# Mixture-of-experts block: the combining stage moved into the experts' loop

**Profile.** The page is one execution under the profiler, slowest core; times in us unless marked ns, Lnnn a source line. Parts: engine busy times, 40 slices in busy tenths (PEclk is TensorE's granted clock), DMA queues, the critical chain, the costliest instruction groups (busy, mean ns, idle before and its releaser), DMA issues. The chain is left out here.

```text
span 2263.9 us, 60188 instructions
## 1 busy us (share of the span) xinstructions
PE 1835.3 (81%) x24804; PEld 1264.4 (56%) x24804; DVE 1737.2 (77%) x2304; ACT 1351.9 (60%) x1944; POOL 879.7 (39%) x821
## 2 busy tenths in 40 slices
PE   1479999998989998998989999899962569999920
PEld 1257776666667666666766666677641135555500
DVE  4469999999889998999999899899974734443434
ACT  0357877777678777777877777787664413232300
POOL 0011552563364346336434733653252022221156
PEclk9889999999999999999999999999985589999965
DMA  2322322332333233223323322322202534444368
GB/s 84 103 79 50 107 75 61 91 102 74 72 98 91 61 90 103 72 78 89 98 59 86 107 76 77 89 80 57 64 29 97 169 103 145 145 142 149 126 202 267
DMA packets 151106, 223.23 MB, mean 99 GB/s; under 512 B 29744, under 2 KB 82992, under 8 KB 150832
## 3 DMA queue, kind: packets, MB, share of 16 engines
q1 hardware_dynamic: 135344, 175.28, 26.7%
q0 software_dynamic: 10880, 35.66, 5.5%
q10 hardware_dynamic: 4608, 8.39, 1.0%
HBM read 119.05 MB, written 60.83 MB: 79 GB/s over the span
## 5 line engine op out<-in xcount | busy, mean ns | idle before, releaser
L764 DVE TENSOR_TENSOR a_p_low<-a_p 128x1024 f16<-128x1024 f32 (+1 forms) x896 | 1095.4, 1245 | 135.7 <-ACT a_p L642 127.3
L642 ACT ACTIVATE a_p<-ps_s 128x1024 f32<-128x1024 f32 (+1 forms) x896 | 862.5, 967 | 382.8 <-PE ps_s L493 375.1
L493 PE MATMUL ps_s<-a_q_stack,a_k_stack 96*128 96x512 f16 (+1 forms) x1664 | 514.7, 384 | 80.7 <-DMA a_k_stack<-a_k_parts 58.2
L604 PE MATMUL ps_o<-a_v,a_p 128*128 128x65 f16 (+1 forms) x6656 | 447.6, 194 | 17.5 <-ACT a_o_sums L668 8.1
L604 PE MATMUL ps_o<-a_v,a_p_low 128*128 128x65 f16 (+1 forms) x6656 | 447.4, 194 | 0.0
L526 PEld LDWEIGHTS ps_p<-wkv,a_ctx 128*128 128x128 f16 x4992 | 330.3, 99 | 163.3 <-DVE a_v L779 56.4
L526 PE MATMUL ps_p<-wkv,a_ctx 128*128 128x128 f16 x4992 | 379.5, 222 | 42.0 <-DVE a_v L779 41.7
L604 PEld LDWEIGHTS ps_o<-a_v,a_p 128*128 128x128 bf16 (+1 forms) x6656 | 352.4, 98 | 98.3 <-DVE a_p_low L764 24.8
L510 PE MATMUL ps_p<-a_ctx,wkv 128*128 128x384 f16 (+2 forms) x1536 | 348.2, 337 | 37.3 <-DVE a_ctx L402 34.6
L604 PEld LDWEIGHTS ps_o<-a_v,a_p_low 128*128 128x128 f16 (+1 forms) x6656 | 317.9, 98 | 0.0
L510 PEld LDWEIGHTS ps_p<-a_ctx,wkv 128*128 128x128 f16 x1536 | 148.1, 98 | 185.0 <-DVE a_ctx L402 31.3
(11 more groups left out here) (219 smaller groups left out, 2041.0 us busy)
## 6 DMA issues: line engine op xcount, KB each, us to landing
a_k_stack<-a_k_parts SPq DMA_DIRECT2D x384, 80.0 KB, 2.1
d_ys<-f_y SPq DMA_DIRECT2D x72, 256.0 KB, 2.5
a_ctx_raw<-in_ctx_dram SPq DMA_DIRECT2D x64, 192.0 KB, 2.5
a_q_stack<-d_q_t SPq DMA_DIRECT2D x96, 128.0 KB, 3.5
a_xm<-in_x_dram SPq DMA_DIRECT2D x8, 1024.0 KB, 5.8
a_ctx_raw<-in_ctx_dram SPq DMA_DIRECT2D x32, 256.0 KB, 4.7
d_q_t<-a_q_parts SPq DMA_DIRECT2D x32, 256.0 KB, 2.7
d_q_full<-a_xm SPq DMA_DIRECT2D x32, 256.0 KB, 2.9
```

What stands on the lines that cost most here:

```text
L493: mm = pe.matmul(t["ps_s"][s % 2][0:r, n * N:(n + 1) * N], t["k_stack"][v % 2][0:TERMS * DH, j, kt * P:kt * P + r], t["q_stack"][v % 2][0: ...
L604: mm = pe.matmul(t["ps_o"][:, q * VC:(q + 1) * VC], part[0:r, n * N + q * P:n * N + (q + 1) * P], val, start=(g == 0 and n == 0 and low == ...
L642: act.activation(t["p"][s % NP][0:r, 0:len(tiles) * N], t["ps_s"][s % 2][0:r, 0:len(tiles) * N], ACT.Exp, scale=float(DH) ** -0.5 / WSCALE ...
L764: dve.tensor_tensor(t["p_low"][s % NP][0:r, 0:n], full, high, ALU.subtract).then_inc(lows, 1)
```

**Timings so far.**

- median of three runs: 2271.1 us (2266.59 to 2273.07)
- the profiled execution, its span: 2265.57 us, 2263.9 us
- attention and norms, up to the first operations of `route`: about 1740 us
- first gather of the experts' loop: 1825.1 us
- last operation of the loop on ACT: starts 2162.50 us
- first gather of `combine`, its last addition: 2168.3 us, 2259.94 us
- share of the span: PE, DVE, ACT, POOL: 81%, 77%, 60%, 39%
- the loop's gathers, from issue to landing (median): 3.3 us
- `combine`'s gathers, from issue to landing (median): 4.8 us

**Reference program.**

```python
# xf: layernorm(x) as (4096, 512); w_gate (512, 8); wi_0, wi_1 (8, 512, 256); wo (8, 256, 512)
top_logits, top_idx = jax.lax.top_k(jnp.dot(xf, w_gate), 2)
weights = jax.nn.softmax(top_logits, axis=-1)
sort_order = jnp.argsort(top_idx.reshape(-1))
sorted_x = jnp.take(xf, sort_order // 2, axis=0)
h0 = jax.lax.ragged_dot(sorted_x, wi_0, group_sizes)
h1 = jax.lax.ragged_dot(sorted_x, wi_1, group_sizes)
out_sorted = jax.lax.ragged_dot(silu(h0) * h1, wo, group_sizes)
out = jnp.take(out_sorted, jnp.argsort(sort_order), axis=0).reshape(-1, 2, 512)
x = x + jnp.einsum('tkd,tk->td', out, weights)
```

**Modification.**

`x2` and `xn` become the two halves of one array `xr` with rows of 4 KB, and the loop's gather fetches both. `route` adds two values to its table, the tile and the lane of the token's other row if that stands earlier in the list, and makes from them `partners` (which row of `ys` to fetch) and `targets` (which row of the output to write); rows without an earlier partner get a number out of bounds, and the DMA leaves those out. In the loop DVE adds each tile's result and its tokens (`begin_sum`), POOL gathers the partners' rows from `ys` six tiles behind the first gather, DVE adds them (`add_other`), and POOL scatters the sums to the output. `combine` and `res` are gone. The core of the diff:

```diff
                     sp.dma_start(token_rows(t["xn"], b, m),
-                                 t["xn_parts"][i % 2][:, :, :].rearrange("p s c -> p (s c)")).then_inc(xn_out[i % 2], 16)
+                                 t["xn_parts"][i % 2][:, :, :].rearrange("p s c -> p (s c)").bitcast(F32)).then_inc(xn_out[i % 2], 16)
...
-                act.wait_ge(tile_ready, c + 1)
-                act.activation(marks[c][:, 0, :, :], tile_hot[c][:, :, :], ACT.Identity,
+                act.wait_ge(tile_ready, TOPK)
+                act.activation(marks[c][:, 0, :, :], tile_hot[c], ACT.Identity,
                                scale=row_1[:, 0:1]).then_inc(marked[c], 1)
                 high_pieces(range(4 + 2 * c, 6 + 2 * c))
...
-                    last = pe.matmul(ps_table[:, 0:4 * TILES], lane_hot[c][:, :, n],
+                    last = pe.matmul(ps_table[:, 0:VALUES * TILES], lane_hot[c][:, :, n],
                                      marks[c][:, :, :, n].rearrange("p v q -> p (v q)"),
                                      start=(c == 0 and n == 0), stop=(c == TOPK - 1 and n == TT - 1))
...
+            done(dve.tensor_tensor(second[:, 1, :], pos[:, 1, :], pos[:, 0, :], ALU.is_gt))
+            dve.tensor_scalar(second[:, 0, :], second[:, 1, :], -1.0, 1.0, ALU.mult, ALU.add)
+            done(dve.tensor_scalar(tile_1[:, :, :], where_f[:, :, :], 1.0, None, ALU.add))
+            for c in range(TOPK):
+                dve.tensor_tensor(other_tile[:, c, :], tile_1[:, 1 - c, :], second[:, c, :], ALU.mult)
+                last = dve.tensor_tensor(other_lane[:, c, :], within_f[:, 1 - c, :], second[:, c, :], ALU.mult)
+            done(last)
+
             dve.wait_ge(spread, 1)
             for c in range(TOPK):
+                dve.tensor_tensor(lane_hot[c][:, :, :], lane, within[:, c, None, :].to_broadcast([P, P, TT]), ALU.is_equal)
+            for c in range(TOPK):
+                dve.tensor_tensor(tile_hot[c], number, where[:, c, None, :].to_broadcast([P, TILES, TT]),
+                                  ALU.is_equal).then_inc(tile_ready, 1)
+            dve.wait_ge(tile_ready, TOPK)
+            low_pieces(1)
+            for c in range(TOPK):
                 over = lambda a: a[:, c, None, :].to_broadcast([P, TILES, TT])
-                dve.tensor_tensor(tile_hot[c][:, :, :], number[:, :, :], over(where), ALU.is_equal).then_inc(tile_ready, 1)
-                dve.wait_ge(tile_ready, c + 1)
-                dve.tensor_tensor(lane_hot[c][:, :, :], lane[:, :, :],
-                                  within[:, c, None, :].to_broadcast([P, P, TT]), ALU.is_equal)
-                dve.tensor_tensor(marks[c][:, 1, :, :], tile_hot[c][:, :, :],
+                dve.tensor_tensor(marks[c][:, 1, :, :], tile_hot[c],
                                   block_f[:, None, :].to_broadcast([P, TILES, TT]), ALU.mult)
+                dve.tensor_tensor(marks[c][:, 2, :, :], tile_hot[c], over(w_high), ALU.mult)
                 low_pieces(2)
-                dve.tensor_tensor(marks[c][:, 2, :, :], tile_hot[c][:, :, :], over(w_high), ALU.mult)
-                dve.tensor_tensor(marks[c][:, 3, :, :], tile_hot[c][:, :, :], over(w_low), ALU.mult).then_inc(marked[c], 1)
+                dve.tensor_tensor(marks[c][:, 3, :, :], tile_hot[c], over(w_low), ALU.mult)
+                dve.tensor_tensor(marks[c][:, 4, :, :], tile_hot[c], over(other_tile), ALU.mult)
+                dve.wait_ge(marked[c], 1)
+                dve.tensor_tensor(tile_hot[c], tile_hot[c], over(other_lane), ALU.mult).then_inc(marked[c], 1)
                 low_pieces(2)
...
-            done(dve.tensor_copy(table[:, :, :].rearrange("p v q -> p (v q)"), ps_table[:, 0:4 * TILES]))
+            done(dve.tensor_copy(table[:, :, :].rearrange("p v q -> p (v q)"), ps_table[:, 0:VALUES * TILES]))
...
+            done(dve.tensor_scalar(empty[:, :], table[:, 4, :], 0.5, float(NOWHERE), ALU.is_lt, ALU.mult))
+            done(dve.scalar_tensor_tensor(out=partner[:, :], in0=table[:, 4, :], scalar=float(P), in1=table[:, 5, :],
+                                          op0=ALU.mult, op1=ALU.add))
+            done(dve.scalar_tensor_tensor(out=partner[:, :], in0=partner[:, :], scalar=float(-P), in1=empty[:, :],
+                                          op0=ALU.add, op1=ALU.max))
+            dve.tensor_copy(t["partners"][:, :], partner[:, :])
+            dve.scalar_tensor_tensor(out=t["targets"][:, :], in0=token[:, :], scalar=-1.0, in1=empty[:, :],
+                                     op0=ALU.add, op1=ALU.max)
             done(dve.tensor_scalar(t["slot_weight"][:, :], t["slot_weight"][:, :], 1.0 / WSCALE, None, ALU.mult))
             low_pieces(E * PIECES)
...
-NX = 4
+NX = 6
 NY = 4
+NZ = 5
+NR = 3
+BEHIND = 6
+ADDED = 4
 
...
-        xs = [sb(f"xs{n}", [P, 2 * C], F16) for n in range(NX)]
+        xs = [sb(f"xs{n}", [P, 2 * C], F32) for n in range(NX)]
...
+        z = [sb(f"z{n}", [P, C], F32) for n in range(NZ)]
+        other = [sb(f"other{n}", [P, C], F32) for n in range(NR)]
...
             def gather(n):
                 if n >= NX:
-                    pool.wait_ge(x_turned, n - NX + 1)
+                    pool.wait_ge(begun, n - NX + 1)
                 pool.indirect_dma_start(
-                    out=xs[n % NX][:, :], out_offset=None, in_=t["xn"][:, :],
+                    out=xs[n % NX][:, :], out_offset=None, in_=t["xr"][:, :],
                     in_offset=bass.IndirectOffsetOnAxis(ap=t["slots"][:, n:n + 1], axis=0)).then_inc(x_in[n % NX], 16)
 
-            for n in range(TILES):
-                gather(n)
+            def gather_other(n):
+                if n == 1:
+                    pool.wait_ge(cleared, 1)
+                if n >= NR:
+                    pool.wait_ge(added, n - NR + 1)
+                pool.wait_ge(y_out[(n - 1) % NY], 16 * ((n - 1) // NY + 1))
+                pool.indirect_dma_start(
+                    out=other[n % NR][:, :], out_offset=None, in_=t["ys"][0:n * P, :],
+                    in_offset=bass.IndirectOffsetOnAxis(ap=t["partners"][:, n:n + 1], axis=0),
+                    bounds_check=n * P - 1, oob_is_err=False).then_inc(other_in[n % NR], 16)
+
+            def scatter(n):
+                pool.wait_ge(added, n + 1)
+                pool.indirect_dma_start(
+                    out=t["out"][:, :], out_offset=bass.IndirectOffsetOnAxis(ap=t["targets"][:, n:n + 1], axis=0),
+                    in_=z[n % NZ][:, :], in_offset=None,
+                    bounds_check=B * N - 1, oob_is_err=False).then_inc(z_out[n % NZ], 16)
+
+            for n in range(TILES + BEHIND + 3):
+                if n < TILES:
+                    gather(n)
+                if BEHIND < n < TILES + BEHIND:
+                    gather_other(n - BEHIND)
+                if n >= BEHIND + 3:
+                    scatter(n - BEHIND - 3)
+            for n in range(NZ):
+                pool.wait_ge(z_out[n], 16 * len(range(n, TILES, NZ)))
 
         @block.sync
         def _(sp):
             for n in range(TILES):
-                if n % 2 == 1 and n // 2 < TT:
-                    sp.dma_start(t["res"][:, n // 2, :], t["x2"][n // 2 * P:(n // 2 + 1) * P, :]).then_inc(t["res_in"], 16)
                 sp.wait_ge(y_ready, n + 1)
                 sp.dma_start(t["ys"][n * P:(n + 1) * P, :], y[n % NY][:, :]).then_inc(y_out[n % NY], 16)
...
+                parts_x = xs[n % NX][:, 0:C].bitcast(F16)
                 for b in range(2 * CC):
-                    last = pe.transpose(ps_x[n % 2][:, b * P:(b + 1) * P], xs[n % NX][:, b * P:(b + 1) * P],
+                    last = pe.transpose(ps_x[n % 2][:, b * P:(b + 1) * P], parts_x[:, b * P:(b + 1) * P],
                                         k["id16"][:, :])
...
                 if n >= NY:
                     act.wait_ge(y_out[n % NY], 16 * (n // NY))
+                    act.wait_ge(begun, n - NY + 1)
                 act.activation(y[n % NY][:, :], ps_y[n % 2][:, :], ACT.Copy,
...
+            def begin_sum(n):
+                dve.wait_ge(y_ready, n + 1)
+                if n >= NZ:
+                    dve.wait_ge(z_out[n % NZ], 16 * (n // NZ))
+                dve.tensor_tensor(z[n % NZ][:, :], y[n % NY][:, :], xs[n % NX][:, C:2 * C],
+                                  ALU.add).then_inc(begun, 1)
+
+            def add_other(n):
+                dve.wait_ge(begun, n + 1)
+                if n >= 1:
+                    dve.wait_ge(other_in[n % NR], 16 * ((n - 1) // NR + 1))
+                dve.tensor_tensor(z[n % NZ][:, :], z[n % NZ][:, :], other[n % NR][:, :], ALU.add).then_inc(added, 1)
+
+            for n in range(NR):
+                last = dve.memset(other[n][:, :], 0.0)
+            last.then_inc(cleared, 1)
             copy_x(0)
-            for n in range(TILES):
-                if n >= 1:
+            for n in range(TILES + ADDED):
+                if 1 <= n <= TILES:
                     copy_inner(n - 1)
                 if n + 1 < TILES:
                     copy_x(n + 1)
```

(103 more changed lines are left out.)

**Outcome.** New time over old: 0.9726, so faster.

| | before | after |
|---|---|---|
| median of four runs | 2272.09 us (2266.59 to 2282.56) | 2211.74 us (2209.55 to 2213.63) |
| ratio | 1 | 0.9726, 95% interval 0.9694 to 0.9758 |
| the profiled execution's span | 2263.9 us | 2209.5 us |

A forecast was written before the change was run, and what follows sets the result against it. PE's matmuls were taken to end the routing stage and PE to pace the loop at 4.55 us a tile, POOL's and DVE's added work fitting under it; -100.7 + 20 + 22 + 5 = -54 us gave 2217 us, between 2198 and 2248.

The forecast's parts named there:

- a stage of its own behind the loop: Behind the loop, from the last scaled result to the end of the span: 100.7 us, all of it removed.
- the work hides in the loop: In the loop: DVE at 3.25 us and POOL at 3.75 us a tile both fit under PE's 4.55 us.
- The routing stage: Before the loop: 16 us more for 64 table matmuls, about 8 for a later start, some 2 back; about 22 longer.
- GpSimd's time a tile: In the loop: three indirect DMAs at 0.95 plus 0.30 us bring POOL to 3.75 us a tile, under PE.
- The way to a slower kernel that the prediction named: In the loop: indirect DMAs holding POOL about 2.2 us make 6.2 us a tile, about 2330 us; chance of slower 0.05.
- 5 us for waits in the last expert's tiles: In the loop's last expert's tiles: traffic of 288 GB/s makes DVE wait for late gathers or scatters, 5 us allowed.
- 20 us for what stands behind the last scaled result: Behind the loop: about eleven indirect DMAs of 1.25 us, a landing of 4 and the kernel's closing, 20 us together.

**Why the prediction was right.**

It forecast 2217 us, 54 us less than before; measured were 2211.7, 60.4 less, a ratio of 0.9726 (0.9694 to 0.9758). The mechanism held. Three terms of its sum were each 1.6 to 3.5 us too high, all to the same side, and one cost that was to fit under TensorE was too low by a tenth and fitted all the same.

- **The main cause, and the term that carried the sum: a stage of its own behind the loop, 100.7 us of which 16.5 are left.** In that stage, behind the experts' loop, GpSimd issued 64 gathers one behind the other, about 1.35 us apart, with TensorE idle. Gathers with rows half as long left the stage at 96.2 us, where two traces with whole rows show 100.7 and 97.7, while the DMA share fell from 0.91 to 0.64: it was the row of issues that took the time. The prediction removed the 100.7 us and put 20 in their place.
- **That the work hides in the loop held.** TensorE had 332 matmuls in 50 us with the combining in the loop and 331 without it, and no gap. With partner gathers, second additions and scatters left out of the changed kernel, the loop took 340.2 us and not 341.0, and the end 12.7 and not 16.5: the combining inside the loop costs 4.6 us in all. The gain isn't saved traffic: the changed kernel moves 225.4 MB and the one before 223.2.
- **The routing stage, whose table for the gathers gets six values a row instead of four, was to grow by 22 us: measured 20.4.** With only this stage changed the kernel took 2293.0 us against 2271.5, so this is a real cost and on the path. The parts were 8 us for the later start (measured 8.9), 16 for table matmuls of 432 columns instead of 288 (measured 13.9, since a matmul went from 0.50 to 0.74 us and not to 0.75, and the wait of 1.2 us between the two halves went), and 2 back behind the table (measured 2.4). The matmuls read their moving operand with 64 bytes from column to column and take 1.7 ns a column at the granted clock of 0.5 (1.2 GHz), where the loop's first 12 matmuls of 512 adjacent columns took 5.30 us at that clock, 0.86 ns a column. That the stride makes the difference was not tried here. The Trainium skill, "SBUF — State Buffer", section "Door 1: The DMA port swizzle", says that each access to a new 16-byte line pays a penalty; the twofold time a column agrees with it.
- **GpSimd's time a tile was mis-sized, without harm.** The prediction took the old stage's 0.95 + 0.30 us for each of the three DMAs, 3.75 us a tile. Measured were 1.18, 1.02 and 1.03 us with 0.30 behind each, 4.13 us of the 4.55. It still fits, but with 0.42 us left and not 0.80; nothing in the prediction's 3.75 secured that. Of the difference 0.15 us lie in the two DMAs with a bounds check and 0.23 in the gather of 4 KB rows. Sixty of this gather's 72 issues began while VectorE's second addition, which the change itself adds, still had 0.2 to 0.3 us to run, and these took 1.10 to 1.18 us. With partner gathers, second additions and scatters left out, its median was 0.94 us. No run moved the addition alone, so this is read from the traces and not tried. A fourth DMA for each tile that moved no data put the loop at GpSimd's 5.25 us a tile and the time at 2270.2 us, where the kernel before stood. The way to a slower kernel that the prediction named, GpSimd as the pace, is thus the right one, and one DMA a tile away. Its price was put too high, though: if the two DMAs with a bounds check held GpSimd for 2.2 us instead of 1.25, the three would take 5.65 us a tile and not 6.2, some 80 us more and not 119, and if only the gather of 4 KB rows did, 4.7 us, some 11 us more. Neither happened: the longest of the three took 1.18 us in the loop's rounds, 1.48 with the pause behind it.
- **5 us for waits in the last expert's tiles: TensorE had none.** The prediction feared late gathers and scatters at 288 GB/s. The traffic came near the loop's end, with 285 GB/s and a DMA share of 0.86 from 2150 to 2170 us, but TensorE was busy throughout; VectorE waited 2.6 us for scatters in the whole loop. So the step from that traffic to lost time is what failed. The loop did take 2.9 us more, about 2.3 of them in its first tile. The first gather, now of 4 KB rows, reached TensorE 4.85 us behind its start and not 3.64; over all traces these are 4.3 to 4.9 us with rows of 4 KB and 3.5 to 3.6 with 2 KB. The first 12 matmuls took 5.30 us and not 4.22: the granted clock stood at 0.50 throughout the first tile (1.2 GHz) and not at 0.60 on average, after 14 to 15 us without a matmul in both kernels. These 1.1 us can't be put down to the change: with the loop as before and only the old stage's rows halved, the same 12 matmuls took 5.30 us too, with the new routing stage alone 4.51.
- **20 us for what stands behind the last scaled result: measured 16.5.** Eleven indirect DMAs were counted and six were left, one gather and five scatters. GpSimd's last gather of 4 KB rows started 20.7 us ahead of the last scaled result, and in that time it had only the two other DMAs of each tile to issue and got through eleven of the seventeen that remained; the landing and the close of the kernel took 7.9 us from the last scatter's start.

The Trainium skill, "DMA: Bandwidth & Descriptors", section "SWDGE vs HWDGE vs iDMA", says that a GpSimd core computes the descriptors of a gather in software before a DMA engine moves any bytes. The runs agree: rows of 1 KB and 2 KB both held GpSimd for 0.95 us, and a scatter that moved nothing for about 1.1.

**What to carry to other kernels.**

Count an indirect DMA as a piece of GpSimd's time (here 1.25 to 1.5 us for 128 rows, whatever it moves), and place the pieces where another engine sets the pace; as a stage of their own they are paid in full. Before moving them, sum that engine's pieces for a round against the round, and leave a margin, since the pieces can take longer in the new place (here 3.75 us expected and 4.13 measured). With 4.13 us against 4.55 the 84 us of the old stage were saved; with a fourth piece, 5.25 us a tile, nothing was left of the gain. And price what the move needs elsewhere: the wider table that made the indices cost 20 us, nearly a quarter of what the hidden stage gave.

**What the runs showed of the hardware.**

- A scatter whose 128 rows are all out of bounds occupied GpSimd as long as one that moves its rows: 1.10 us on average beside 1.05 for the real scatters in the same run. Its 66 scatters added 0.04 MB to the 54.6 MB of GpSimd's queue. So leaving rows out saves DMA traffic and no issue time.
- An indirect DMA held GpSimd longer when it was issued while VectorE was in the middle of an addition of 128x512 f32 with both operands in SBUF. The gather of 4 KB rows took 1.10 to 1.18 us in the 60 cases where 0.2 to 0.3 us of such an addition were left, and 0.94 to 0.98 in 11 of the 12 others (the very first took 1.19). In the kernel before, the gathers of the old stage took 0.95 us where no addition ran at their start, 1.02 with 0.2 us of one left, 1.20 with 0.4 and 1.42 with 0.6. The traces of the half rows, the new routing stage and the fourth DMA show the same. An addition that began after the issue, or had 0.1 us left, mostly added nothing. This is read from five traces; no run moves the additions alone.
- The median of the gather of 4 KB rows was 0.94 us with no combining in the loop, 0.97 with four DMAs a tile and 1.18 in the changed kernel, and the old gathers of 1 and 2 KB rows had 0.95: the size of the row does not set it.
- Rows of 2 to 4 KB gathered and scattered, with 256 KB stores beside them, ran at 285 GB/s and a share of 0.86 without a wait of TensorE.
